# FP4 weights of the feed-forward part quantised inside the state-space stage's first preparation

## The diff under test

The stage of its own is gone. The three weights are loaded into slots of the ring `hb`, which holds nothing before the first batch's products with B, and are quantised there in place by DVE, in `first(0)` of the second stage: gate before the first two parts of x's quantisation, up between the second and the third, down last. PE transposes gate after the second convolution, up after the fourth, down after the third step-size product, into the four banks of `ps_dA`; ACT copies four transposes (88 rows each) or up to four (128 rows each) with one instruction where there was one for each. x is loaded first and the other loads are reordered; DVE takes its statistics before it makes the diagonal matrices, and normalises batch 0 in POOL's place.

```diff
--- before.py
+++ after.py
-def prepare_fp4_weights(nc, io, W):
-
-    RT, NT = 88, 8
...
-            for n, w in enumerate((io["L0_ffn_w_gate"], io["L0_ffn_w_up"])):
-                sp.dma_start(up_raw[:, n, :].rearrange("p (t k) -> p t k", t=NT),
-                             w.rearrange("(t p) k -> p t k", p=RT)).then_inc(loaded, 16)
-                sp.wait_ge(loaded, 16 * (n + 1))
-            sp.dma_start(down_raw[:, :].rearrange("p (t k) -> p t k", t=2),
-                         io["L0_ffn_w_down"].rearrange("(t p) k -> p t k", p=P)).then_inc(loaded, 16)
...
-            st = Steps(steps_sem, dve)
-            for n in range(2):
-                dve.wait_ge(loaded, 16 * (n + 1))
-                if n:
-                    dve.wait_ge(quant, n)
-                fp4_steps(dve, st, up_raw[:, n, :], up_q[:, n, :], blk, work, RT, NT * H).then_inc(grid, 1)
-                dve.wait_ge(grid, n + 1)
-                scale_blocks(dve, up_q[:, n, :], blk, RT, NT * H).then_inc(quant, 1)
-            dve.wait_ge(loaded, 48)
-            dve.wait_ge(quant, 2)
-            fp4_steps(dve, st, down_raw[:, :], down_q[:, :], blk, work, P, 2 * I).then_inc(grid, 1)
-            dve.wait_ge(grid, 3)
-            scale_blocks(dve, down_q[:, :], blk, P, 2 * I).then_inc(quant, 1)
-            st.end()
...
-            for i, (n, src, dst, rows, cols) in enumerate(moves):
-                pe.wait_ge(quant, n + 1)
-                if i >= 4:
-                    pe.wait_ge(copied, i - 3)
-                pe.transpose(turned[0:rows, i % 4, 0:cols], src, W["ident"][0:cols, 0:cols]).then_inc(turned_ready, 1)
...
+        RT, NT = 88, 8
+        slots = lambda a, rows, n: hb[0:rows, a:a + 2, :, :].rearrange("p r g t -> p (r g t)")[:, 0:n]
+        gate_rows, up_rows, down_rows, w_work = slots(0, RT, NT * D), slots(2, RT, NT * D), slots(4, P, 2 * I), slots(6, P, NT * D)
+        blk_w = [h[:, i, 0:3 * n].rearrange("p (a g) -> p a g", a=3) for i, n in enumerate((128, 128, 88))]
...
-            load(w_in[:, :, :], io["W_inT"].rearrange("(c p) n -> p c n", p=P))
-            load(w_xp[:, :, :], io["W_xprojT"].rearrange("(c p) n -> p c n", p=P))
-            load(w_out[:, :, :], io["W_outT"].rearrange("(c p) n -> p c n", p=P))
-            load(conv_w[:, :, :], io["L0_attn_conv_w"].rearrange("(c p) o k -> p c (o k)", p=P))
-            load(a_neg[:, :, :], io["L0_attn_A_log"].rearrange("(c p) n -> p c n", p=P))
-            load(cols[:, :, :], io["mamba_cols"])
-
-            sp.wait_ge(s_zero, 1)
-            load(w_dt[0:R, :], io["W_dtT"])
+            def load_first():
+                sp.dma_start(xn[:, :, :], io["x"][0].rearrange("(t p) d -> p t d", p=P)).then_inc(x_in.s, 16)
+                for dst, src in ((a_neg[:, :, :], io["L0_attn_A_log"].rearrange("(c p) n -> p c n", p=P)),
+                                 (cols[:, :, :], io["mamba_cols"]),
+                                 (conv_w[:, :, :], io["L0_attn_conv_w"].rearrange("(c p) o k -> p c (o k)", p=P))):
+                    sp.dma_start(dst, src).then_inc(s_c, 16)
+                sp.dma_start(gate_rows.rearrange("p (t k) -> p t k", t=NT),
+                             io["L0_ffn_w_gate"].rearrange("(t p) k -> p t k", p=RT)).then_inc(w_loaded, 16)
+                load(w_in[:, :, :], io["W_inT"].rearrange("(c p) n -> p c n", p=P))
+                load(w_xp[:, :, :], io["W_xprojT"].rearrange("(c p) n -> p c n", p=P))
+                sp.wait_ge(s_zero, 1)
+                load(w_dt[0:R, :], io["W_dtT"])
+                load(w_out[:, :, :], io["W_outT"].rearrange("(c p) n -> p c n", p=P))
+                sp.wait_ge(w_loaded, 16)
+                sp.dma_start(up_rows.rearrange("p (t k) -> p t k", t=NT),
+                             io["L0_ffn_w_up"].rearrange("(t p) k -> p t k", p=RT)).then_inc(w_loaded, 16)
+                sp.wait_ge(w_loaded, 32)
+                sp.dma_start(down_rows.rearrange("p (t k) -> p t k", t=2),
+                             io["L0_ffn_w_down"].rearrange("(t p) k -> p t k", p=P)).then_inc(w_loaded, 16)
...
+            pool.memset(W["ident"][:, :], 0.0).then_inc(ident0, 1)
+            pool.wait_ge(ident0, 1)
+            pool.affine_select(out=W["ident"][:, :], in_=W["ident"][:, :], compare_op=ALU.not_equal, fill=1.0,
+                               base=0, pattern=[[-1, P]], channel_multiplier=1).then_inc(ident_ready, 1)
...
+
+                    if s == NORM[t] and (not isinstance(n, int) or n):
                         pool.tensor_scalar(xn[:, t, :], xn[:, t, :], mv[:, t, 0:1], rstd[:, t:t + 1],
                                            ALU.subtract, ALU.mult).then_inc(xn_ready.s, 1)
...
+                        if s == 0 and not prev:
+
+                            pool.wait_ge(w_turned, 11)
...
+            def constants():
+                dve.wait_ge(s_c, 48)
+                dve.wait_ge(ident_ready, 1)
+                dve.wait_ge(s_zero, 6)
+                for c in range(IC):
+                    dve.tensor_scalar(diag_d[:, c, :], W["ident"][:, :], cols[:, 2, c:c + 1], None, ALU.mult)\
                         .then_inc(s_aneg, 1)
-            dve.tensor_scalar(a_neg[:, :, :], a_neg[:, :, :], -1.0, None, ALU.mult).then_inc(s_aneg, 1)
+                    for j in range(4):
+                        dve.tensor_scalar(diag_c[:, c, j, :], W["ident"][:, :], conv_w[:, c, j:j + 1], None, ALU.mult)\
+                            .then_inc(s_aneg, 1)
+
+            def negative():
+                dve.wait_ge(s_aneg, 1 + 5 * IC)
+                dve.tensor_scalar(a_neg[:, :, :], a_neg[:, :, :], -1.0, None, ALU.mult).then_inc(s_aneg, 1)
+
+            def normalise(n):
+                dve.wait_ge(g_steps.s, g_steps.at(n, 2))
+                for t in range(TT):
+                    dve.tensor_scalar(xn[:, t, :], xn[:, t, :], mv[:, t, 0:1], rstd[:, t:t + 1],
+                                      ALU.subtract, ALU.mult).then_inc(xn_ready.s, 1)
+
+            def quantise(i, rows, p, n):
+                dve.wait_ge(w_loaded, 16 * (i + 1))
+                if i:
+
+                    dve.wait_ge(w_scaled, i)
+                ws.link(fp4_steps(dve, ws, rows, rows, blk_w[i], w_work, p, n))
+                scale_blocks(dve, rows, blk_w[i], p, n).then_inc(w_scaled, 1)
...
             def first(n):
-                for s in range(SCANS):
-                    prepare(n, s)
+                prepare(n, STATS)
+                constants()
+                normalise(n)
+                quantise(0, gate_rows, RT, NT * D)
+                negative()
+                prepare(n, XQ[0])
+                prepare(n, XQ[1])
+                quantise(1, up_rows, RT, NT * D)
+                prepare(n, XQ[2])
+                quantise(2, down_rows, P, 2 * I)
...
+            def take_rows(turned, g):
+                act.wait_ge(w_turned, g + 1)
+                k, half = divmod(g % 4, 2)
+                act.activation(turned[:, k, half * HALF:(half + 1) * HALF], dA[:, k, half, 0:HALF], ACT.Copy)\
...
+            def take_down(g):
...
             def first(n):
                 for s in range(SCANS):
                     prepare(n, s)
+                    if s == U[1]:
+                        for g in range(4):
+                            take_rows(W["gateT"], g)
+                    if s == U[3]:
+                        for g in range(4, 8):
+                            take_rows(W["upT"], g)
+                    if s == ABS[2]:
+                        for g in range(3):
+                            take_down(g)
+                act.wait_ge(s_aneg, 2 + 5 * IC)
+                act.wait_ge(w_copied, 11)
 
...
-            pe.wait_ge(s_w, 16 * 7)
+            pe.wait_ge(ident_ready, 1)
             pe.wait_ge(s_zero, 6)
-            pe.wait_ge(s_aneg, 2 + 5 * IC)
+            pe.wait_ge(s_w, 16 * 4)
+            pe.wait_ge(s_aneg, 1 + 5 * IC)
...
+            def turn_rows(rows, g):
+
+                k, half = divmod(g % 4, 2)
+                if g >= 4:
+                    pe.wait_ge(w_copied, g - 3)
+                for i in range(4):
+                    t = 4 * half + i
+                    last = pe.transpose(dA[:, k, half, i * RT:(i + 1) * RT], rows[:, t * D + k * P:t * D + (k + 1) * P],
+                                        W["ident"][0:RT, 0:RT])
+                last.then_inc(w_turned, 1)
...
+            def turn_down(g):
+                pe.wait_ge(w_copied, 8 + g - 3)
+                tiles = [(g, k) for k in range(4)] if g < 2 else [(0, 4), (1, 4), (0, 5), (1, 5)]
...
             def first(n):
                 for s in range(SCANS):
                     prepare(n, s, False)
+                    if s == CONV[1]:
+                        pe.wait_ge(w_scaled, 1)
+                        for g in range(4):
+                            turn_rows(gate_rows, g)
+                    if s == CONV[3]:
+                        pe.wait_ge(w_scaled, 2)
+                        for g in range(4, 8):
+                            turn_rows(up_rows, g)
```

(56 more changed lines are left out.)

## What the kernel has to compute

```python
def fp4_quant_dequant(x):                       # blocks of 16 along the last dim
    scale = jnp.maximum(jnp.max(jnp.abs(xb), axis=-1, keepdims=True) / 6.0, 1e-12)
    xn = xb / scale
    idx = jnp.searchsorted(_MID, jnp.abs(xn))
    return (_GRID[idx] * jnp.sign(xn) * scale).reshape(shape)

def fp4_linear(x, w):
    return jnp.einsum('bsk,nk->bsn', fp4_quant_dequant(x), fp4_quant_dequant(w))

def _L0_ffn_ref(x, w_gate, w_up, w_down):       # 704x256, 704x256, 256x704
    h = _silu(fp4_linear(x, w_gate)) * fp4_linear(x, w_up)
    return fp4_linear(h, w_down)

x = L0_attn_x
xn = _layernorm(x, axis=-1)
x = x + _L0_attn_ref(xn, ...) + _L0_ffn_ref(xn, L0_ffn_w_gate, L0_ffn_w_up, L0_ffn_w_down)
xn = _layernorm(x, axis=-1)
x = x + _L1_attn_ref(xn, ...) + _L1_ffn_ref(xn, ...)
```

## Where the time went without the edit

| | before |
|---|---|
| time, median of 3 runs (lowest to highest) | 3510.61 us (3509.2 to 3513.47) |
| the profiled execution's own time | 3512.49 us |
| its span in the trace | 3510.6 us |
| busy over the span: PE, DVE, ACT, POOL | 3200.0, 2497.7, 1771.1, 1581.7 us |
| PE busy, by 40 slices of 88 us, in tenths | `1799999989899986999999889999999999999997` |
| granted TensorE clock, same slices | `9899999999999998999999989999999999999999` |

### Profiler output for the unedited kernel

How to read it: one execution, slowest core, us unless ns; L and a number is a source line. 1 busy time by engine, 2 the same in 40 slices (tenths; PEclk the granted TensorE clock), 3 DMA queues, 4 the chain that set the end, 5 groups by cost and what they waited for, 6 DMA issues and landing times. The chain is left out here.

```text
span 3510.6 us, 50669 instructions
## 1 busy us (share of the span) xinstructions
PE 3200.0 (91%) x16204; PEld 1867.5 (53%) x16204; DVE 2497.7 (71%) x3778; ACT 1771.1 (50%) x4156; POOL 1581.7 (45%) x974
## 2 busy tenths in 40 slices
PE   1799999989899986999999889999999999999997
PEld 1245454454445443566666546666666666666665
DVE  5499999999999995677776655555555555555563
ACT  1575867768685752556665433333333333333332
POOL 0456665666656562000000055555555555555552
PEclk9899999999999998999999989999999999999999
DMA  1466666766667582211000000000001100000000
GB/s 51 150 228 218 233 236 212 249 213 240 215 229 240 207 275 87 91 36 36 24 24 18 25 7 18 18 18 18 18 18 36 48 25 24 24 24 18 24 18 18
DMA packets 146655, 343.31 MB, mean 98 GB/s; under 512 B 14898, under 2 KB 78470, under 8 KB 146582
## 3 DMA queue, kind: packets, MB, share of 16 engines
q1 hardware_dynamic: 138134, 334.02, 28.1%
q10 hardware_dynamic: 8448, 8.39, 0.7%
HBM read 320.87 MB, written 21.50 MB: 98 GB/s over the span
## 5 line engine op out<-in xcount | busy, mean ns | idle before, releaser
L581 POOL TENSOR_TENSOR hb<-bcB,du 128x1024 f32<-128x1024 f32 x256 | 601.3, 2351 | 318.2 <-DVE hb L681 278.7
L670 DVE TENSOR_TENSOR_SCAN ps_dA<-ps_dA,hb 128x1024 f32<-128x1024 f32 x256 | 585.8, 2288 | 63.7 <-ACT ps_dA L831 63.4
L1053 PE MATMUL ps_y<-hb,ident 128*128 128x512 f32 x1024 | 496.5, 613 | 71.1 <-DVE hb L681 71.1
L1888 POOL TENSOR_TENSOR c_pr<-c_pr,c_inv 128x512 f32<-128x512 f32 (+1 forms) x256 | 233.4, 933 | 382.6 <-DVE c_inv L2010 382.6
L1053 PEld LDWEIGHTS ps_y<-hb,ident 128*128 128x128 f32 x1024 | 188.5, 193 | 310.7 <-issue 184.1
L1418 ACT ACTIVATE b_pr<-b_ps_s,b_negmax 128x256 f32<-128x256 f32 (+1 forms) x512 | 263.4, 526 | 163.8 <-DVE b_negmax L1332 161.4
L2127 ACT ACTIVATE c_pr<-c_ps_s,c_negmax 128x256 f32<-128x256 f32 (+1 forms) x512 | 223.3, 446 | 228.0 <-DVE c_negmax L1992 151.0
L831 ACT ACTIVATE ps_dA<-delta,a_neg 128x511 f32<-128x511 f32 x512 | 330.1, 676 | 1.1
L681 DVE TENSOR_TENSOR hb<-ps_dA,bcC 128x1024 f32<-128x1024 f32 x256 | 312.2, 1219 | 6.1 <-issue 0.3
L2371 PE MATMUL c_ps_s<-c_hT,c_w 128*128 128x512 f32 x576 | 260.9, 599 | 0.9 <-ACT c_hT L2170 0.9
L1865 POOL TENSOR_TENSOR c_q_cos<-c_q_cos,c_q_sin 128x1024 f32<-128x1024 f32 x64 | 150.8, 2357 | 232.1 <-DVE c_q_sin L1972 232.1
(11 more groups left out here) (245 smaller groups left out, 6221.4 us busy)
## 6 DMA issues: line engine op xcount, KB each, us to landing
bcB<-bc_scratch SPq DMA_DIRECT2D x256, 512.0 KB, 4.4
bcC<-bc_scratch SPq DMA_DIRECT2D x256, 512.0 KB, 4.7
c_x<-stream_scratch SPq DMA_DIRECT2D x16, 512.0 KB, 5.3
c_xr<-stream_scratch SPq DMA_DIRECT2D x16, 512.0 KB, 4.2
xn<-in_x_dram SPq DMA_DIRECT2D x8, 512.0 KB, 5.4
xr<-in_x_dram SPq DMA_DIRECT2D x8, 512.0 KB, 5.3
x_scratch<-xr SPq DMA_DIRECT2D x8, 512.0 KB, 7.1
b_x<-x_scratch SPq DMA_DIRECT2D x8, 512.0 KB, 4.4
```

The costliest lines, as they stand in the source:

```text
L581: pool.tensor_tensor(hb[:, s % RING, :, :], bcB[:, s % ROWS, :, :], bc(du[:, c % 2, :].unsqueeze(1), [P, NG, T]), ALU.mult)\
L670: dve.tensor_tensor_scan(flat(h_all), flat(h_all), flat(tile), 0.0, ALU.mult, ALU.add)\
L1053: last = pe.matmul(ps_y[:, :], W["ident"][:, :], hb[:, r % RING, i, :], start=False, stop=(g == GROUPS - 1 and i == terms - 1))
L1888: pool.tensor_tensor(rows, rows, bc(inv[:, u, :].unsqueeze(2), [P, 2, w]), ALU.mult)\
```

## A guess before measuring

The start, a DVE weight chain then batch 0's PE and ACT chain without overlap, sets the first scan; queue terms summed to 89.5 us instead of 140.5, 51 less than 3510.6: 3460 us, 8 in 10 between 3453 and 3468.

## Measured

Run time went down by 1.5%.

| | before | change |
|---|---|---|
| median (lowest to highest) | 3510.81 us (3509.2 to 3513.47), 4 runs | 3456.9 us (3452.39 to 3463.14), 4 runs |
| ratio | | 0.9847, 95% interval 0.9826 to 0.9868 |
| span of the profiled execution | 3510.6 us | 3450.3 us |
| first scan (its start) | 140.52 us | 84.94 us |

What follows compares the result with a forecast made beforehand.

Steps and rivals of the forecast that it cites:

- The end of the path: Work after the first scan is left alone, so the scan's move from 140.5 to 89.5 us gives 51 us less in total.
- The stage that goes: Weight stage, barrier and next seeding, ending at 59.52 us, are removed; the seeding stays, so the merged stage begins at 5 us.
- Start of the stage to x's transposes: Estimated 14.5 us instead of 21.2, with x loaded first (7 for a load) and normalising on DVE; PE starts at 19.5.
- x's transposes to the x_proj product: PE needs 31.9 us plus 3.3 each for gate's and up's transposes and a 1 us wait; x_proj begins at 59.
- main doubt: PE's clock, granted 0.78 before the scan: new waits for DVE may put more preparation at the lower level, 2 to 5 us.
- The wait of PE for the up weights: PE arrives at up's transposes at 54.7 us, DVE finishes up at 55.7, so PE waits 1 us.
- x_proj to the first scan: 28.0 us with ACT the limit, plus about 2.5 for down's transposes and copies; down ready near 70, asked for about 75.
- Quantising in series: With all 43 us of quantising in series with the preparation, the first scan would come near 125 us, still sooner than before.
- The strongest way to a slower kernel: New tile placement adds 0.24 us to each of 256 scan steps: 61 us, time 3521 us; chance of slower 0.01.

## Review

### Why the prediction was right, and where its terms were off

The main cause of the measured outcome: the quantising of the FFN weights, 42.6 us of VectorE (DVE) work, ran alone in a stage of its own while TensorE (PE) and ScalarE (ACT) idled, and now runs while those two prepare batch 0, on which DVE had little to do. The first scan, behind which the change touches nothing, moved from 140.5 to 84.9 us, 55.6 us sooner; the medians moved from 3510.8 to 3456.9 us. When the one-stage kernel was run with DVE quantising all three weights ahead of x's statistics, the first scan came at 128.8 us and the time was 3503.0 us. So up to 43.9 of the 55.6 us are this overlap, and at least about 40: that order also had DVE wait for the first weights until 16.7 us, some 4 us longer than with gate loaded first (an estimate from gate's load of 7.2 us before). The rest is the removed beginning of a stage, the new start and the grouped copies, with 2.3 us of clock in it.

**The end of the path.** The prediction took the first scan as the point that moves all the rest. That held. In two profiles of the change the rest took 3365.4 and 3375.2 us, with 3370.1 before in between. The forecast was 51 us at this point and so in the total; the point moved by 55.6, the medians by 53.9, and in a second set of runs beside the kernel before by 51.4 (3461.1 against 3512.4).

**The stage that goes.** It was predicted that the seeding of the semaphores (raising each once on GpSimd before a stage) stays and the merged stage begins at 5 us; its first load was issued at 5.47, where it was issued at 59.52. Right.

**Start of the stage to x's transposes.** Predicted 14.5 us instead of 21.2, measured 15.96 (5.47 to 21.43). x landed after 4.8 us, sooner than the 7 assumed, and was normalised by 17.3 us, but PE's first wait also covers w_out, which landed only at 21.4: a wait that the sum did not have. With the old weight stage kept and only this start made new, the first scan came 10.0 us sooner (130.5); in the change the same start gives 5.2, as the gate weights now load ahead of w_out.

**x's transposes to the x_proj product.** This term was mis-sized: predicted 39.5 us (31.9, twice 3.3 for the transposes of gate and up, a wait of 1), measured 33.2. Two things made it shorter.

First, the transposes. 3.3 us was the length of 16 transposes with a copy each out of four PSUM buffers, on a PE at its lower clock; now 16 take 1.38 and 1.43 us. Grouping (four transposes to a bank, one copy for the four) is a part of that, the clock the larger one: with w_out loaded last, 16 grouped transposes at 0.50 of the clock took 2.61 us. One transpose took 354 ns there and in the kernel before, and 239 ns at full clock.

Second, the clock again, 2.3 us: the first eight convolution matmuls took 3.71 us here and 5.97 before. The prediction named the clock as its main doubt, on the slow side. In the second profile of the change they took 5.61, so this part is luck of the execution.

The wait of PE for the up weights, forecast at 1 us, was 0.91, but by two misses that cancel. PE came to up's transposes at 52.4 us instead of 54.7, and DVE had up ready at 53.2 instead of 55.7, since it began gate at 17.2, when x was normalised, and not at 19.5. In the second profile PE came at 54.6, up was ready at 52.6, and there was no wait. So which of the two queues sets the x_proj product changes with the clock of the convolutions, and the two first scans, 84.9 and 86.2 us, differ by less than the 1.9 us between those convolutions.

On grouped copies the Trainium skill, "Perfetto Trace Analysis", section "Optimizing Scalar/DVE Operations", says that scalar and vector operations pay an overhead per instruction and that fewer and larger ones can raise throughput where the engine is saturated. The trace agrees: ACT took 3.12 us for 16 copies of 88 columns before and 1.53 us for 4 copies of 352 now.

**x_proj to the first scan.** Predicted 28.0 + 2.5 = 30.5 us, limited by ACT; measured 30.3, with ACT busy for 20.6 of the last 23. The down weights were ready at 67.2 and PE asked for them at 71.1, so DVE was in time, as forecast. The size is right for a reason that is only in part the one given. With the FFN weights left out this stretch took 28.9 us, so down's transposes and copies cost 1.4 us and not 2.5. The other 0.9 is PE's clock: the two matmuls of the third step size took 2.07 us at 0.50 of the clock and 1.12 before at 1.00, and ACT waited 2.16 us for them instead of 1.21. That is the doubt the prediction had named.

**Quantising in series.** The prediction put the first scan of that order near 125 us; it came at 128.8. The conclusion drawn from it, sooner than the 140.5 before, held.

**The rest of the kernel.** The strongest way to a slower kernel was a slower scan step by new placement. It did not occur: the median scan took 2287 ns before and after. What did vary is the granted clock: two profiles of the same change differ by 11.1 us, 9.8 of them behind the first scan, at 0.99 against 0.97 of the clock in the scan stage. The four times of the change went from 3452 to 3463 us, so its median of 3456.9 is known to about 5 us, and the last term of such a sum deserves a range of that width. In all, the misses at the first scan are -6.3 on the term between transposes and x_proj and +1.5 on the one before it, +0.5 on the stage's begin and -0.2 on the last: the first scan came at 84.9 instead of 89.5.

**What is left.** With the FFN weights left out altogether the first scan came at 75.5 us, so all the work on them still costs 9.5 us. To take PE's wait for w_out away did not help by itself: with w_out loaded last PE started at 19.8 us but then waited 2.46 us for the up weights, its clock was at 0.66 from 50 to 60 us, and the first scan came at 87.9. With up also quantised ahead of x's parts the wait was gone, the clock stayed at 1.00 and the scan came at 83.9, though its first convolutions were 2.1 us longer, which shortens such a wait too; its median of 3458.5 us can't be told from the change's 3461.1 on the same chip.

### What to carry to other kernels

A stage whose one busy engine is idle in the next stage can be folded into it; the gain is the shift of the first point that both old stages feed, and it is found by adding up each engine's queue up to the places where they meet. Where two queues meet evenly, speeding up one alone turns into a wait, and a wait of PE can cost more than its length. Take the price of a step from the form that it will have, not from rows in which it waited for something that the change removes, and look at the clock at which those rows were taken. To price an overlap by putting the work back in series, check that the serial order does not stand and wait for a load that it could have had first.

### What the runs showed of the hardware

- A wait of 2.46 us of PE ahead of up's transposes, after 23.8 us in which it was busy without a break, was followed by 0.50 of the clock from 53 to 56 us, its lower level of 1.2 GHz; a wait of 0.91 us at the same place was not, and the clock stayed at 1.00, 2.4 GHz. The Trainium skill, "TensorE: Matmul & The Clock Gate", section "HAM oscillation — how this bites in real kernels", tells of waits between groups of matmuls that bring the slow clock back; the row with the longer wait agrees. The length of one wait does not decide it: in the kernel before, the granted clock fell to 0.60 from 119.3 to 121.2 us and to 0.50 behind that, after waits of 0.68 and 1.36 us with 1.12 us of matmuls between them; in the change the same two waits left it at 1.00 (61.4 to 62.6 us), and it was at 0.50 from 64.5 us, after a third wait of 1.98.
- After the idle start the first matmuls ran at half pace (four of 512 columns in 3.78 us, later in 1.88), although the granted clock of those stretches is shown as 1.00: in such a stretch the duration of a matmul tells its clock, not that row. The eight convolution matmuls that followed took 3.71 us in one execution of the change and 5.61 in another. The Trainium skill, "TensorE: Matmul & The Clock Gate", section "Part 1: The HAM clock gate", says that the point where the clock rises moves from run to run; these two profiles agree. In the old weight stage too the row shows 1.00 where a transpose took 354 ns, its length at 0.50 of the clock in the run with w_out last, against 239 ns at full clock.
- Beginning a stage costs time: in the kernel before, from 54.3 us, where the last copy of the old weight stage ended, to 59.5, where the next stage issued its first load, no engine did arithmetic.
- Sixteen transposes of 88 columns took 3.26 us with a copy each over four buffers, 2.61 us grouped by four at 0.50 of the clock, and 1.38 us grouped at 1.00.
